# Latent attention of a four-layer decoder: the causal mask is accumulated in PSUM by TensorE, and the order of steps is renewed

**Profile.** The page is one execution under the profiler, slowest core; times in us unless marked ns, Lnnn a source line. Parts: engine busy times, 40 slices in busy tenths (PEclk is TensorE's granted clock), DMA queues, the critical chain, the costliest instruction groups (busy, mean ns, idle before and its releaser), DMA issues.

```text
span 5937.1 us, 132505 instructions
## 1 busy us (share of the span) xinstructions
PE 5049.5 (85%) x56241; PEld 3711.9 (63%) x56241; DVE 3616.8 (61%) x9657; ACT 2391.6 (40%) x4612; POOL 715.0 (12%) x735
## 2 busy tenths in 40 slices
PE   4756788899898898998789898889889988988897
PEld 3544666567676666766666666756666765665664
DVE  7562567655666666566665665666666566656553
ACT  2112344443434444344344533443543444443431
POOL 6351001101001001000001100000100100000000
PEclk7666799999998999999899999999999988998997
DMA  1112000012010000111001111101001210100010
GB/s 56 25 46 91 30 12 19 7 33 66 13 45 11 30 28 12 56 38 43 26 2 38 32 36 38 58 2 31 19 19 35 64 34 3 36 23 1 14 47 25
DMA packets 144939, 184.71 MB, mean 31 GB/s; under 512 B 46074, under 2 KB 73826, under 8 KB 143714
## 3 DMA queue, kind: packets, MB, share of 16 engines
q1 hardware_dynamic: 144354, 176.23, 9.9%
HBM read 164.32 MB, written 11.57 MB: 30 GB/s over the span
## 4 chain that ended last, share of the span: by engine, by line
PE 67%; DVE 14%; ACT 6%; issue 3%; DMA 1%; POOL 1%; SPq 0%; DVEq 0%; POOLq 0%; ACTq 0%
PE g_bank L2646 8%; PE g_bank L2661 7%; PE g_bank L1555 6%; PE g_bank L1577 6%; PE g_bank L1527 5%; DVE g_tops L1620 4%; ACT g_keys_exps L1607 3%; PE g_bank L1588 3%; PE g_bank L1497 2%; PE g_bank L1902 2%; PE g_bank L2385 2%; PE g_bank L1436 2%; PE g_bank L1993 2%; PE g_bank L1912 1%; PE g_bank L2247 1%
## 5 line engine op out<-in xcount | busy, mean ns | idle before, releaser
L1620 DVE TENSOR_REDUCE g_tops<-g_bank 128x4 f32<-128x308 f32 (+1 forms) x1536 | 812.5, 575 | 413.6 <-PE g_bank L1527 410.9
L1607 ACT ACTIVATE g_keys_exps<-g_bank 77x512 f32<-77x512 f32 (+1 forms) x1536 | 800.3, 596 | 610.8 <-PE g_bank L1555 610.3
L1370 POOL TENSOR_TENSOR g_rstd<-g_rstd,minus_half 128x4 f32<-128x4 f32 x224 | 230.8, 1031 | 4288.9 <-DVE g_rstd L1352 4288.5
L2661 PEld LDWEIGHTS g_bank<-region,g_keys_exps 128*128 128x128 f32 x4096 | 520.4, 192 | 187.8 <-issue 178.9
L2646 PE MATMUL g_bank<-g_xT,region 128*128 128x512 f32 x1024 | 554.7, 624 | 21.8 <-DVE g_keys_exps L2686 12.0
L2661 PE MATMUL g_bank<-region,g_keys_exps 128*128 128x128 f32 x4096 | 545.4, 278 | 11.0 <-DVE g_base L2693 10.7
L1555 PE MATMUL g_bank<-g_qa,g_keys_exps 32*77 32x128 f32 (+1 forms) x12288 | 479.7, 296 | 84.3 <-DVE g_o L1640 55.6
L1555 PEld LDWEIGHTS g_bank<-g_qa,g_keys_exps 32*77 32x77 f32 (+1 forms) x12288 | 400.7, 178 | 197.7 <-DVE g_o L1640 79.0
L1577 PE MATMUL g_bank<-g_keys_exps,g_v 77*32 77x128 f32 (+1 forms) x12288 | 448.8, 291 | 60.5 <-DVE g_tops L1620 58.1
L1527 PE MATMUL g_bank<-g_keys_exps,g_qa 32*128 32x154 f32 (+1 forms) x6144 | 404.7, 377 | 105.1 <-ACT g_keys_exps L1607 91.8
L1601 ACT ACTIVATE g_oT_sc<-g_bank 128x512 f32<-128x512 f32 x384 | 229.5, 598 | 627.2 <-PE g_bank L1577 626.4
(11 more groups left out here) (374 smaller groups left out, 9046.2 us busy)
## 6 DMA issues: line engine op xcount, KB each, us to landing
region<-L_w_in SPq DMA_DIRECT2D x512, 256.0 KB, 2.9
region<-xT_in SPq DMA_DIRECT2D x16, 256.0 KB, 2.8
z_scratch<-m_uT SPq DMA_DIRECT2D x1, 4096.0 KB, 11.0
g_oT_sc<-z_scratch SPq DMA_DIRECT2D x16, 256.0 KB, 3.0
g_xT<-xT_in SPq DMA_DIRECT2D x16, 256.0 KB, 4.1
g_o<-x_in SPq DMA_DIRECT2D x16, 256.0 KB, 4.3
out<-g_x SPq DMA_DIRECT2D x16, 256.0 KB, 2.3
region<-weights_in SPq DMA_DIRECT2D x1, 3020.5 KB, 9.9
```

Source lines behind the costliest of these rows:

```text
L1370: e.tensor_tensor(g.rstd[:, :], g.rstd[:, :], g.s["minus_half"], ALU.pow).then_inc(*b.gpsimd(st + " rstd"))
L1607: e.activation(g.p[0:nk, r, :, :], bank[r][0:nk, :].rearrange("p (u q) -> p u q", u=4), ACT.Exp, scale=scale).then_inc(*b.scalar(f"{st} p ...
L1620: e.tensor_reduce(g.tops[:, :, first:first + 2], src, AX, ALU.max).then_inc(*b.vector(f"{st} top {n} {r}"))
L2661: ins = e.matmul(bank[1][:, n * D:(n + 1) * D], g.gated_hid[:, x % 2, c, n * T:(n + 1) * T], weights.part(f"w2 {x}", c), start=c == n == 0 ...
```

**Timings so far.**

- time, median of 3 runs: 5946.84 us (5941.74 to 5958.27)
- profiled execution: time, span: 5938.98 us, 5937.1 us
- granted TensorE clock, mean: 0.913
- TensorE matmul (PE) busy: 5049.5 us, 85%
- TensorE weight load (PEld) busy: 3711.9 us, 63%
- VectorE (DVE) busy: 3616.8 us, 61%
- ScalarE (ACT) busy: 2391.6 us, 40%
- the chain that ended last: PE 67%, DVE 14%, ACT 6%, issue 3%

**Reference program.**

```python
def _L1_attn_ref(x, wq, wk_down, wv_down, wk_up, wv_up, wo):
    D_MODEL, N_HEADS, N_KV, HEAD_DIM, D_LAT = (128, 8, 2, 128, 32)
    ...
    q = (x @ wq).reshape(Bq, Tq, N_KV, N_REP, HEAD_DIM)
    k_lat = (x @ wk_down).reshape(Bq, Tq, N_KV, D_LAT)
    v_lat = (x @ wv_down).reshape(Bq, Tq, N_KV, D_LAT)
    k = jnp.einsum('bkhl,ld->bkhd', k_lat, wk_up)
    v = jnp.einsum('bkhl,ld->bkhd', v_lat, wv_up)
    scores = jnp.einsum('bqhrd,bkhd->bhrqk', q, k) * scale
    causal = jnp.tril(jnp.ones((Tq, Tq), dtype=bool))
    scores = jnp.where(causal, scores, jnp.finfo(scores.dtype).min)
    probs = jax.nn.softmax(scores, axis=-1)
    y = jnp.einsum('bhrqk,bkhd->bqhrd', probs, v)
    y = y.reshape(Bq, Tq, N_HEADS * HEAD_DIM)
    return y @ wo
```

**Modification.** The causal mask (0 or -2^100) is kept in a second, bfloat16 copy. For each sequence, ahead of the scores, one matmul for each of the two banks multiplies the identity by this copy, repeated four times over the 512 columns, and starts the accumulation; the score matmuls add to it. VectorE no longer adds the mask. It takes one maximum over each bank and writes the shifted scores of each bank to SBUF, and each bank's transposes wait for their own half. The heads lie in another order in `lat_sc` and `lat_p`. `ORDER` and `GIVEN` are new strings throughout; the first and last lines of TensorE's order and the first line of `GIVEN` are shown.

```diff
 ORDER = {
     "tensor": (
-        "0000000000000000000000000000000000000000000000000000000000101011111000100101001010101100110010111001"
-        "1001011001110010110000000101001000010100011101122010001101121121121100110111221212220010011001100102"
...
-        "0110201101201101112112101100010110110100111010011100110112112112211011002002002020022220200222220220"
-        "0202222022000220222202200022022020220202200022222022022022022220202200200000000000000000000000000000"
-        "0000000000000000000000000000000000000000000000000000000000000000"),
+        "0000000000000000000000000000000000000000000000000000000000000000000000000000000000000000000000000000"
+        "0000110111010001000101111101001010100001111101111010111110000101001001101010101101010101101111110110"
+        "1100110100000011111010101011010110110100110110001011011000101010101010111101000010110100101110010021"
...
+        "1212012222211020020210201010012221212110112112211201021121101100102002101211020111101011011011110110"
+        "0110111011110110001101101120212101020120112112020202020202202000020020222022220200020202002020222020"
+        "0220200202200202002200202222220200200000002202222020220200022020020022202000202022020200022022200002"
+        "2202020200200202222020222202220022022202202002202220220220202202200220220220222222202202202220022020"
+        "2202000000000000000000000000000000000000000000000000000000000000"),
...
 GIVEN = (
-    "00010203101201130013022121220013000213112200011301001322110001131221002002031011230011122322111110222300"
...
+    "00010203000201131013010213010013011213010021200123021320021103120022111003221011201113000220031111201322"
...
@@ latent_tensor
         if n:
             e.wait_ge(*b.vector[f"a1 oT {n - 1}"])
             e.wait_ge(*b.scalar[f"a1 p {n - 1} 1"])
+        for i in range(2):
+            e.matmul(seqs(bank[i][:, :]), s["ident4"][:, 0, :], over(s["causal"][:, :], 1, 4), start=True, stop=False)
         for pair in range(2):
             if pair:
                 e.wait_ge(*b.tensor[f"a1 scores {n} 0"])
@@ -1991,11 +1991,11 @@
                     rows = slice(64 * pair + 32 * i, 64 * pair + 32 * i + 32)
                     at = (2 * pair + kv) * T
                     ins = e.matmul(bank[i][:, at:at + T], g.lat_q[rows, kv, n, :], g.lat_k[rows, kv, n, :],
-                                   start=True, stop=True)
+                                   start=False, stop=pair == 1 and kv == 1)
             ins.then_inc(*b.tensor(f"a1 scores {n} {pair}"))
             yield
         for i in range(2):
-            e.wait_ge(*b.vector[f"a1 shifted {n}"])
+            e.wait_ge(*b.vector[f"a1 shifted {n} {i}"])
             for j in range(4):
                 ins = e.transpose(bank[i][:, j * T:(j + 1) * T], g.lat_sc[:, 4 * i + j, :], g.k["ident"])
             ins.then_inc(*b.tensor(f"a1 turned {n} {i}"))
@@ -2004,11 +2004,11 @@
         for kv in range(KV):
             for h in range(HQ):
                 e.matmul(bank[0][32 * h:32 * h + 32, kv * T:(kv + 1) * T], g.lat_v[:, n, kv, :],
-                         g.lat_p[:, 2 * h + kv, :], start=True, stop=True)
+                         g.lat_p[:, 4 * (h % 2) + 2 * (h // 2) + kv, :], start=True, stop=True)
         for kv in range(KV):
             for h in range(HQ):
                 ins = e.matmul(bank[0][32 * h:32 * h + 32, (KV + kv) * T:(KV + kv + 1) * T], g.k["ones"],
-                               g.lat_p[:, 2 * h + kv, :], start=True, stop=True)
+                               g.lat_p[:, 4 * (h % 2) + 2 * (h // 2) + kv, :], start=True, stop=True)
         ins.then_inc(*b.tensor(f"a1 out {n}"))
         yield
@@ latent_vector
     top = g.small[:, 40:48]
     for n in range(SEQS):
         e.wait_ge(*b.tensor[f"a1 scores {n} 1"])
-        for h in range(HQ):
-            at = h // 2 * KV * T
-            e.tensor_tensor(g.lat_sc[:, 2 * h:2 * h + 2, :], bank[h % 2][:, at:at + KV * T].rearrange("p (v k) -> p v k", v=KV),
-                            over(g.k["causal"], 1, KV), ALU.add).then_inc(*b.vector(f"a1 masked {n} {h}"))
+        for i in range(2):
+            e.tensor_reduce(top[:, 4 * i:4 * i + 4], seqs(bank[i][:, :]), AX, ALU.max).then_inc(*b.vector(f"a1 top {n} {i}"))
             yield
-        e.wait_ge(*b.vector[f"a1 masked {n} 3"])
-        e.tensor_reduce(top, g.lat_sc, AX, ALU.max).then_inc(*b.vector(f"a1 top {n}"))
-        yield
-        e.wait_ge(*b.vector[f"a1 top {n}"])
-        e.tensor_tensor(g.lat_sc, g.lat_sc, over(top, 2, T), ALU.subtract).then_inc(*b.vector(f"a1 shifted {n}"))
-        yield
+        for i in range(2):
+            e.wait_ge(*b.vector[f"a1 top {n} {i}"])
+            e.tensor_tensor(g.lat_sc[:, 4 * i:4 * i + 4, :], seqs(bank[i][:, :]), over(top[:, 4 * i:4 * i + 4], 2, T),
+                            ALU.subtract).then_inc(*b.vector(f"a1 shifted {n} {i}"))
+            yield
@@ setup_scalar
     for i in range(4):
         e.activation(s["ident4"][:, i, :], w.k["ident"], ACT.Copy).then_inc(*w.scalar(f"ident4 {i}"))
         yield
+    e.activation(s["causal"][:, :], w.k["causal"], ACT.Copy).then_inc(*w.scalar("causal"))
@@ decoder_phase
-            "ident4": sb("ident4", P, 4, P, dt=BF16), "x3_bq": sb("x3_bq", P, 1),
+            "ident4": sb("ident4", P, 4, P, dt=BF16), "causal": sb("causal", P, T, dt=BF16), "x3_bq": sb("x3_bq", P, 1),
```

More of the change, by code:

```diff
@@ new lines @@
+        "1200200020002002020101100112102121211212121221212121201010110001011101020122122102120201210110002101"
+        "0100120201101012101220220102010012121211122121211122212112112120102212102210202202000000100012020202"
+        "0002012001020012210211211212102112001020221101021102112020120211200111110011012111021121110211120012"
+        "0121002102111212210112201210010110111100021012201122022222002002200002022020002022020211021221211122"
+        "2121120120021012001200212102111121212202122110101211221011002002020202022202002022202002021021221000"
@@ new lines @@
+        "2202020200200202222020222202220022022202202002202220220220202202200220220220222222202202202220022020"
+        "2202000000000000000000000000000000000000000000000000000000000000"),
+    "scalar": (
+        "0000000000000000000000000000000000000000000000000000000000000000000000000000000100001100000110111000"
+        "1111001011011010111100101111110000110100110001010110000111011111100000100000001111010010011000011000"
+        "0011000001100000011110111000111100101111001010111021022011112212002201122220210022220000222220000022"
+        "2220121000012101000012022021121000200221122122001202101120022200111121111112200001111010000111102120"
+        "0002201111000102110201111200210111012210111102102011110101222202112201011100011011011022220120111222"
+        "2211120202221111222200121111012200111120010020121112122010000211000011221020001011102211211220000220"
+        "0111122212111100212222111121222211110102220221202200000112001020020202112222012222120012012220202102"
+        "2221020211002212112001221202122022120010002200200002212010000222211000002222200000202222121122200211"
+        "2011120001111220220211111022122101211202210111110022102200001122222000022222000002222202100020110210"
+        "0020110121110101001101102022000021020000112110100002102100100202011200202110200220011020001111201110"
+        "0011111220001111122000011110100001111012000011220222001002201101222212100222200102222211002010222200"
+        "1210012111100002201111000010111100001011011000202120111121112222000111010122022202202111101011111201"
+        "1112201222111120101220110102211012201101110221122222001122100222201112222211112222211111222221211110"
+        "0000102201111200001220120002021101101002020112120000102121210122220011112222111112222211111222212112"
+        "1101022021220221100010002200200220011222122022221210001222002121022221200212210201121220210222120210"
+        "2100220020001122200002222110000202222020000222200000202221221120011011221022020111100122111102122200"
+        "2211110101011122022100001222222000012222102000202220121012000011100020121021100110011011002220000120"
+        "2000012110100001202100001102021120002112001102200220000211110111000111102200111110002021111100000111"
+        "1102100002202211002001202101122212001002022122200122220101200001122222100200111100000221111000001111"
+        "1000010202112011122100111220122112221212212110101112010111021202202102111120211111102201011012201110"
+        "2112011012222101222111222200212212120211101222212111122221201111001220011101201021220020020112001100"
+        "1220002001110122121000110220220111100122221111212222111121222211112010202122200001010102002220020021"
+        "2122212012001222020120022221020122221020211001222100212210000122020201221200002220000011220200002212"
+        "0120000201222210021022211201112020222020120111101201112012221111000100122002111212212200001102222000"
+        "0202222000020222200002012222010200100021000101122121101120000211201120000200002010201121101002102001"
```

(124 more changed lines are left out.)

239 lines of the change are left out of this document (43 added, 196 removed), and 7 rows, old and new, of the table BATCH.

**Estimate beforehand.** TensorE was taken to set the pace. Mask matmuls add 35 us, shorter waits remove 45 to 50; the order loses 10 to 20 early, regains some 10 in the tail and 10 to 20 mid-kernel: likeliest 5927 us, range 5865 to 5992.

**Outcome.** Change in run time: -1.3%.

The changed kernel takes 5876.27 us (median of 4 runs, 5854.56 to 5877.45), the kernel before 5945.26 us (median of 4): a ratio of 0.9871, 95% interval 0.9844 to 0.9899. It is faster by 1.3%, about 77 us by the ratio and 69 us by the medians. In a later comparison on another occasion the two gave 5858.96 and 5937.44 us, ratio 0.9872 (0.9851 to 0.9893).

What follows compares the result with a forecast made beforehand.

Steps and rivals of the forecast that it cites:

- The way: Whole kernel: the sign of the change, chances 0.44 faster, 0.27 within 0.3%, 0.29 slower.
- the larger unknown: Whole kernel: the effect of the renewed order of steps, called less certain than that of the new work.
- The removed VectorE work: Latent attention, VectorE: 4.09 us per sequence becomes 2.74, so 1.35 us less, 87 us of VectorE over the kernel.
- TensorE's waits: Latent attention's transposes waiting for the shift: nearly 35 of 46.6 us should go, as they start after about 2.0 us.
- TensorE's other waits: TensorE outside those transposes: VectorE being 2% freer may take another 10 to 15 us from its waits.
- The mask on TensorE: Latent attention: 128 added bfloat16 matmuls of 512 columns, 35 us on the engine that sets the pace.
- The new work in all: Latent attention, without the order: 35 us added, 45 to 50 taken away, about 12 us less.
- The renewed order: Whole kernel: 10 to 20 us lost early, some 10 back in the tail, about 10 to 20 won in the middle.
- the start: Early stretch with few batches: thread 1's first TensorE step after 104 steps of thread 0, not 58; 10 to 20 us lost.
- the tail: Last stretch, where thread 0 runs alone: shrinks from 93 to 60 steps, giving some 10 us back.
- the middle: Middle of the kernel: an order fitted to the shorter VectorE steps should win about 10 to 20 us.

**Why the prediction was right, and which term it mis-sized.**

The prediction put the likeliest time at 5927 us, in a range from 5865 to 5992; 5876 us lies inside, near its fast end. The way was forecast rightly. The range held because it was wide, since the order was called the larger unknown: the gain was forecast as 20 us and measured as 69 to 77.

**The main cause.** The gain of 1.3% comes from the new work and the new order together, and from neither alone. With the new latent attention under the old order and bank assignment the kernel took 5929 us against 5938 (ratio 0.9978, 0.9960 to 0.9996), a gain of about 13 us. With the old latent attention under the new order it took 5978 us (1.0069, 1.0054 to 1.0084), a loss of about 41 us. With both it takes 0.9872 (0.9851 to 0.9893), a gain of about 76 us. Each engine makes its steps in one fixed order, so a step that a wait holds back holds back all of that engine's steps behind it, those of the other threads too. The new order puts TensorE's transposes of the latent attention so soon behind the scores that VectorE's old mask, maximum and shift of 4.09 us do not fit in between: with the old work under the new order TensorE waited there 109.3 us, 57 times for 64 sequences. With the new maxima and shifts, 2.72 us for a sequence, and the first bank released after 2.05 us, it waited 21.5 us, 26 times. Under that order the new work is worth 117 us, from 1.0069 to 0.9872; under the old one, 13. With the new work under the new order, but both banks' transposes held until the second shift, the ratio was 0.9941: so 76 of the 117 us come without the early release of the first bank, and 41 with it.

**The removed VectorE work.** The prediction took 4.09 us per sequence down to 2.74 us. The steps now sum to 2.72 us (twice 684 and twice 678 ns). Right. Of the 87 us that VectorE was to save over the kernel, 82 show in these steps (busy 249.3 us in all before, 166.8 after), and 69 in VectorE as a whole: its other instructions were busy 13 us more, for which the cause stays open.

**TensorE's waits.** It was forecast that of the 46.6 us for which TensorE's transposes waited for VectorE's shift nearly 35 would go. In the changed kernel 25 us went (21.5 us are left), and with the new work under the old order 28 us. Another 10 to 15 us were to go from TensorE's other waits, because VectorE is freer. With the new work alone nothing of that is seen: TensorE's other waits in the batches (ahead of instructions that write their banks) sum to 629 us before and 637 us with it.

**The mask on TensorE.** It was forecast as 35 us of busy time, counted in full. It is 40.1 us of busy time, but leaving the mask matmuls out of the changed kernel gave only about 21 us (ratio 0.9836, 0.9819 to 0.9854, against 0.9872, 0.9851 to 0.9893; the difference is 5 to 38 us). So about half of it seems to lie in time in which TensorE would have stood idle, and counting its added busy time as added time was probably too dear here, though TensorE is busy 86% of the span.

**The new work in all.** The sum of these terms was about 12 us less. With the new work alone, under the old order, it was about 13 us. Right in size, but partly by luck: the mask's price was put too high, and so were the shortened wait and the gain from other waits, and these offset each other.

**The renewed order.** This is the term that was mis-sized. It was put at 10 to 20 us lost at the start, 10 won in the tail and 10 to 20 won in the middle, so at 0 to 20 us won, and added to the price of the work as a term of its own. From the new work under the old order to the new work under the new order the time falls by 63 us (0.9978 to 0.9872); with the old work the same change of order loses 41 us. So work and order are not two terms to be added. Where the 63 us lie, the traces of the two kernels with the new work show in three stretches, from 600 to 900, from 1200 to 5000 and from 5000 us to the end (length, busy PE, PEld, VectorE, ScalarE, GpSimd, granted clock, DMA share, GB/s). First the new work under the old order:

```profile
600.00:900.00 300.00, 252.66 (x3173) 193.22 (x3166) 182.03 (x481) 132.68 (x247) 16.70 (x16) 0.89 0.09 29
1200.00:5000.00 3800.00, 3395.48 (x37860) 2493.26 (x37858) 2304.94 (x6299) 1637.48 (x3009) 339.62 (x309) 0.95 0.11 31
5000.00:5930.00 930.00, 795.24 (x7967) 567.73 (x7966) 512.76 (x1412) 353.78 (x641) 76.14 (x69) 0.92 0.08 24
```

The same three stretches of the changed kernel:

```profile
600.00:900.00 300.00, 234.61 (x2589) 171.20 (x2590) 156.25 (x399) 107.60 (x200) 15.79 (x15) 0.82 0.05 15
1200.00:5000.00 3800.00, 3412.86 (x38303) 2507.47 (x38302) 2360.16 (x6439) 1668.94 (x3067) 352.10 (x319) 0.96 0.10 31
5000.00:5873.00 873.00, 768.10 (x8136) 550.50 (x8134) 512.69 (x1394) 354.89 (x645) 75.16 (x67) 0.95 0.09 27
```

The start loses, as was forecast: from 600 to 900 us TensorE is busy 234.61 us under the new order and 252.66 under the old, 18 us less, and at a mean granted clock, between the two levels of 1.2 and 2.4 GHz, of 0.82 of the upper one against 0.89. In the new order the second thread's first step on TensorE is the 105th and not the 59th, and the third thread's the 299th and not the 148th. How far the work has come can be read from ScalarE, which has the same work in both kernels (2391 and 2389 us in all). From 600 to 900 us it does 25 us less under the new order, and from 1200 to 5000 us it does 31 us more (1668.94 against 1637.48). As it is busy some 43% of that stretch, an estimate from these rows is that the start loses some 60 us in this stretch alone and the middle wins some 70, each far more than forecast. At 5000 us the two are level: ScalarE has 354.89 and 353.78 us of work left, VectorE 512.69 and 512.76. For this the new order needs 873 us and the old 930, so the end brings the 57 us by which these two executions differ. (Another execution of the changed kernel had 353.69 us of ScalarE's work left and needed 866 us.) TensorE is idle 105 us of it against 135, and its mean granted clock is 0.95 against 0.92. The prediction gave the end 10 us, a sixth of that, from the steps that one thread makes alone (93 before, 60 after, on TensorE).

The end is faster with the old work as well. From 5000 us to the end, in the same columns, the old work under the old order (the kernel before) and under the new one:

```profile
5000.00:5937.00 937.00, 801.04 (x7950) 573.58 (x7945) 517.36 (x1418) 352.15 (x638) 77.09 (x69) 0.90 0.08 24
5000.00:5981.00 981.00, 855.04 (x8904) 616.44 (x8904) 573.95 (x1540) 388.94 (x707) 77.61 (x70) 0.94 0.09 27
```

ScalarE does 0.38 us of work in each microsecond of the end under the old order, with either work, and 0.40 (old work) and 0.41 (new work) under the new one. But the old work comes to 5000 us with 37 us more of ScalarE's work undone than under the old order. So the gain at the end comes with the order; what the shorter VectorE steps decide is whether the middle makes up for the start. Two waits of TensorE that stayed long with the new work under the old order are shorter under the new one: 93.0 us for the exponentials ahead of an attention's scores became 67.0 us, and 24.7 us ahead of the next sequence's scores of the latent attention became 10.1.

**What the order is tight about.** In the changed kernel the shift is in two halves, and the first bank's transposes start after the first. Making them wait for the second, with not one instruction more, cost 41 us (5899.7 against 5859.0 us; ratios 0.9941 against 0.9872), and TensorE's wait there grew from 22.3 to 48.5 us. The Trainium skill, Perfetto Trace Analysis, section Optimizing Scalar/DVE Operations, says that where the two engines are not saturated but make bubbles on others, breaking up instructions may let work be completed sooner. The traces agree: VectorE is busy 60%, and the release that comes 678 ns sooner is worth those 41 us. VectorE's load counts beside it: one more reduction behind the shifts, which restored VectorE's 3619 us of busy time and left the wait at the transposes at 21.5 us, cost about 35 us. So not only the chain from the scores to the transposes matters: VectorE busier by 69 us cost about half of that, while TensorE's waits for VectorE elsewhere grew by 17 us.

**What stays open.** Which part of the new order brings the 63 us was read from the traces, one execution of each kernel, and not isolated, and why the end goes faster under it is not shown; nor was the order of steps separated from the bank assignment, which was renewed with it. In the two kernels that mix work and order, steps were joined or left empty so that their number fits the order; what this costs is not shown. The mask's price was measured under the new order alone.

**What to carry to other kernels.**

Where each engine's order is fixed ahead, most of a saving on one engine may be paid out only when the order is made anew for it: here 13 us without and 76 us with the new order. The converse was seen as well: the order made for the short steps cost the longer ones 41 us. So neither part could be judged alone. To price such a change, look for the place where the engine that sets the pace takes up a result, and ask how long before that the other engine releases it: here a release 0.68 us later, 64 times, cost 41 us, while of 40 us of work added to the engine that sets the pace only about half seems to have shown in the time.

**What the runs showed of the hardware.**

The bfloat16 mask matmuls of 512 columns, onto all 128 partitions, took more of TensorE's busy time here, 40.1 us for 128, than the like ones of the cross-attention, onto 77 partitions, 70.2 us for 256 before and 67.8 after. A maximum from a PSUM bank of 512 columns took 684 ns, and one over 1024 columns in SBUF had taken 1213 ns: the two halves from PSUM together are 155 ns dearer than the whole from SBUF, and the path is still shorter, because the mask additions are gone.
